# Router logits taken as eight more columns of the value and output projections, with the first normalisation on ScalarE

## The diff under test

- The value and output weights get eight more columns. For the values these are the router's weights less their mean over the rows, wgc; for the output they are the output projection times wgc, made once at the start. A row's logit, before it is divided by the second deviation, is then the value projection's extra column times the row's first deviation (kept in std1) plus the output projection's extra column: two small operations on DVE. The exponential takes the second deviation's inverse as its scale.
- The second normalisation on ScalarE, its four transposes, the copy out of the bank, the eight logit matmuls, the copy of the logits and their transpose go.
- The first normalisation moves from DVE to ScalarE, as a scale and an offset; GpSimd makes the offset and the deviation by three more small operations.
- The two halves of the values and of the output projection lie in two banks, M1 and M2; the turned input has two buffers and is copied out at the end of the step before; the transposes of the next group lie between the two value halves.
- Routing is one step earlier, so there are 21 steps, and the slot stores of two groups share a step at the start and at the end.

```diff
-AHEAD = 6
+AHEAD = 5
...
-        wh = [sb(f"wh{m}", [P, KC, D], F32R) for m in range(4)]
-        wl = [sb(f"wl{m}", [P, KC, D], F32R) for m in range(4)]
-        wgs = sb("wgs", [P, KC, 32], F32)
-        lgs = sb("lgs", [GB * 32, S], F32)
+        wh = [sb(f"wh{m}", [P, KC, D + E * (m // 2)], F32R) for m in range(4)]
+        wl = [sb(f"wl{m}", [P, KC, D + E * (m // 2)], F32R) for m in range(4)]
+        wgs = sb("wgs", [P, KC, E], F32)
+        wgc = sb("wgc", [P, KC, E], F32)
+        meanw = sb("meanw", [P, P], F32)
+        xg = sb("xg", [P, NB, E], F32)
+        std1 = sb("std1", [P, NB], F32)
+        lg = sb("lg", [P, GB, E], F32)
...
-        rs1 = sb("rs1", [P, GB], F32)
+        factors1 = sb("factors1", [P, 4, GB], F32)
+        rs1, mm1, mr1, minus = (factors1[:, q, :] for q in range(4))
         xn = sb("xn", [P, GB, D], F32)
-        xth = sb("xth", [P, KC, GT], F32R)
-        xtl = sb("xtl", [P, KC, GT], F32R)
+        xth = [sb(f"xth{i}", [P, KC, GT], F32R) for i in range(2)]
+        xtl = [sb(f"xtl{i}", [P, KC, GT], F32R) for i in range(2)]
...
+        def value_bank(b):
+
+            return (bM1, bM2)[b]
...
+            def factors(g):
+
+                wait(pool, v_ve1, g.times(1, 1))
+                wait(pool, a_xn, g.times(1))
+                pool.tensor_tensor(rs1[:, :], ve1[:, :], halfneg[:, 0:GB], ALU.pow).then_inc(p_rs1, 1)
+                if g.off == 0:
+                    pool.wait_ge(v_minus, 1)
+                pool.tensor_tensor(mm1[:, :], mv1[:, :, 0], minus[:, :], ALU.mult).then_inc(p_mm1, 1)
+                wait(pool, p_rs1, g.times(1, 1))
+                wait(pool, p_mm1, g.times(1, 1))
+                pool.tensor_tensor(mr1[:, :], mm1[:, :], rs1[:, :], ALU.mult).then_inc(p_mr1, 1)
+                pool.tensor_tensor(std1[:, GB * g.off:GB * (g.off + 1)], ve1[:, :], rs1[:, :], ALU.mult).then_inc(p_sd1, 1)
...
+            STORES = {i: (i - 6,) for i in range(8, NG + 4)}
+            STORES[7], STORES[NG + 4] = (0, 1), (NG - 2, NG - 1)
...
-                    if g and s == (0 if i < 2 else 5):
-                        wait(pool, v_ve1, g.times(1, 1))
-                        pool.tensor_tensor(rs1[:, :], ve1[:, :], halfneg[:, 0:GB], ALU.pow).then_inc(p_rs1, 1)
+                    if g and s == (0 if i < 2 else 4):
+                        factors(g)
                     g = group(n, i - 4)
                     if g and s == 7:
                         wait(pool, v_ve2, g.times(1, 1))
-                        if g.off == 0:
-                            pool.wait_ge(v_minus, 1)
-                        pool.tensor_tensor(mm2[:, :], h[:, GB * g.off:GB * (g.off + 1), D + 1], minus[:, 0:GB], ALU.mult
-                                           ).then_inc(p_mm2, 1)
                         pool.tensor_tensor(h[:, GB * g.off:GB * (g.off + 1), D + 2], ve2[:, :], halfneg[:, 0:GB], ALU.pow
                                            ).then_inc(p_rs2, 1)
-                        wait(pool, p_rs2, g.times(1, 1))
-                        wait(pool, p_mm2, g.times(1, 1))
...
+                    if s in (5, 7):
+                        for g in STORES.get(i, ()):
+                            store_slots(group(n, g), s // 6)
...
+            def norm1(g):
+                wait(act, p_mr1, g.times(1, 1))
+                for b in range(GB):
+                    last = act.activation(xn[:, b, :], h[:, GB * g.off + b, 0:D], ACT.Identity,
+                                          bias=mr1[:, b:b + 1], scale=rs1[:, b:b + 1])
+                last.then_inc(a_xn, 1)
+
             for m in range(4):
+                if m == 1:
+                    norm1(group(0, 0))
...
-                def second_norm(g):
-
...
+                def heads_of(g, b):
+
+                    act.activation(va[g.slot][:, b, :, 0:DK], value_bank(b)[:, 0:D].rearrange("p (h d) -> p h d", d=DK),
+                                   ACT.Copy)
+                    act.activation(xg[:, GB * g.off + b, :], value_bank(b)[:, D:D + E], ACT.Copy).then_inc(a_V[b], 1)
+
+                g0, g2, g3, g4, g5, nxt = (group(n, i - k) for k in (0, 2, 3, 4, 5, -1))
+
+                if i == 0:
+                    from_bank(xth[0], bM0, pe_T, g0, a_xth)
+                    spread_rows()
+                if i < 2:
+                    norm1(nxt)
+                scores(0)
+                if g5:
+                    wait(act, v_dl, g5.times(1, 1))
+                    wait(act, p_rs2, g5.times(1, 1))
                     for b in range(GB):
-                        row = h[:, GB * g.off + b, :]
-                        last = act.activation(xn2[:, b, :], row[:, 0:D], ACT.Identity, bias=mr2[:, b:b + 1],
-                                              scale=row[:, D + 2:D + 3])
-                    last.then_inc(a_xn2, 1)
-
...
-                if g0:
-                    from_bank(xth, bM0, pe_T, g0, a_xth)
...
+                        last = act.activation(ex[:, b, :], dl[:, b, :], ACT.Exp,
+                                              scale=h[:, GB * g5.off + b, D + 2:D + 3])
+                    last.then_inc(a_ex, 1)
 
                 values(g4, 1)
-                if g5 and not final(g5):
-                    second_norm(g5)
...
+                scores(5)
                 values(g3, 0)
-                scores(5)
-                if g5:
...
+                if nxt and i > 1:
+                    norm1(nxt)
                 scores(6)
-                if g5:
-                    wait(act, pe_lg, g5.times(1, 1))
-                    act.activation(lgs[:, :], logit_bank(g5)[0:GB * 32, 0:S], ACT.Copy).then_inc(a_lg, 1)
                 scores(7)
-                if g4 and final(g4):
-                    second_norm(g4)
                 if g0:
 
-                    wait(act, pe_V, g0.times(1, 1))
                     wait(act, pe_PV, g0.back(RING - 1).times(UNITS))
-                    act.activation(va[g0.slot][:, :, :, 0:DK].rearrange("p b h d -> p (b h) d"),
-                                   bM1[:, :].rearrange("p (c d) -> p c d", d=DK), ACT.Copy).then_inc(a_V, 1)
+                    wait(act, pe_V, g0.times(GB, 1))
+                    heads_of(g0, 0)
+                if nxt:
+                    from_bank(xth[nxt.off % 2], bM0, pe_T, nxt, a_xth)
+                if g0:
+                    wait(act, pe_V, g0.times(GB, 2))
+                    heads_of(g0, 1)
...
+            for c in range(KC):
+                last = pe.matmul(bC[1][:, 0:E], meanw[:, :], wgs[:, c, :], start=(c == 0), stop=(c == KC - 1))
+            last.then_inc(pe_wg, 1)
...
+            pe.wait_ge(v_wg, 1)
+            for k in range(KC):
+                for c in range(KC):
+                    last = pe.matmul(bC[1][:, (1 + k) * E:(2 + k) * E], wraw[:, 3, c, k * P:(k + 1) * P], wgc[:, c, :],
+                                     start=(c == 0), stop=(c == KC - 1))
+            last.then_inc(pe_wg, 1)
...
+            def values_of(g, b):
+
+                passes(value_bank(b)[:, 0:D + E],
+                       [lambda k, t=t: t[:, k, b * S:(b + 1) * S] for t in (xth[g.off % 2], xtl[g.off % 2])],
+                       [lambda k, w=w: w[2][:, k, :] for w in (wh, wl)]).then_inc(pe_V, 1)
...
+                        wait(pe, v_base, g.back(5).times(1, 2))
+                        wait(pe, a_V[1], g.times(1))
+                        project(g, bM2, 1).then_inc(pe_K, 1)
                     if g and s == 7:
-                        wait(pe, v_h1, g.back(4).times(1, 1))
-                        wait(pe, a_V, g.times(1))
...
+                        wait(pe, v_lg, g.back(4).times(1, 1))
+                        wait(pe, a_V[0], g.times(1))
+                        if g.off == 0:
+                            pe.wait_ge(a_wg, 2)
+                            pe.wait_ge(v_wg, 3)
+                        values_of(g, 0)
+                    if g and g.off == 0 and s == 7:
+                        idle_work(bPV, 3)
+                    nxt = group(n, i + 1)
+                    if nxt and s == 7:
+                        wait(pe, a_xn, nxt.times(1, 1))
+                        wait(pe, v_qr, nxt.times(1))
+                        wait(pe, v_on, nxt.back(4).times(GB, 1))
+                        turn4(bM0, xn).then_inc(pe_T, 1)
                     if g and s == 7:
-                        if g.off == 1:
-                            idle_work(bPV, 3)
...
+                        wait(pe, a_V[1], g.times(1))
+                        wait(pe, a_nm, g.back(2).times(1, 1))
+                        wait(pe, a_k1, g.times(1, 1))
+                        wait(pe, v_kr, g.times(1, 1))
+                        values_of(g, 1)
...
+                        wait(pe, a_nm, g.times(1, 3) if group(n, i - 2) else NG)
                         for b in range(GB):
-                            last = passes(bM1[:, b * D:(b + 1) * D],
+                            last = passes(value_bank(b)[:, 0:D + E],
```

(167 more changed lines are left out.)

94 lines of the change are left out of this document (23 added, 71 removed).

## The computation

```python
h = take(weight, x)                               # [32, 128, 256]
h = h + attn(layernorm(h))                        # q, k, v, o: 256x256, 16 heads of 16, causal softmax
f = layernorm(h).reshape(4096, 256)
logits = f @ wg                                   # [4096, 8]
scores = softmax(logits); top1 = argmax(scores); combine_w = scores[top1]
rank = cumsum(one_hot(top1), axis=0)[top1] - 1    # place in the expert's queue
valid = rank < 641                                # int(4096 / 8 * 1.25) + 1
y = gelu(buf[e] @ W1[e] + b1[e]) @ W2[e] + b2[e]  # buf: the rows of f by expert and rank
out = h + where(valid, y[slot], 0) * combine_w
```

## The kernel as it stood

| what | us |
|---|---|
| time, median of 3 runs (lowest, highest) | 605.69 (605.39, 606.08) |
| profiled execution: its time, its span | 608.49, 606.7 |
| TensorE busy (share of the span) | 558.3 (92%) |
| DVE busy | 397.4 (66%) |
| ScalarE busy | 359.6 (59%) |
| GpSimd busy | 269.0 (44%) |

### Profiler output for the unedited kernel

How to read it: one execution, slowest core, us unless ns; L and a number is a source line. 1 busy time by engine, 2 the same in 40 slices (tenths; PEclk the granted TensorE clock), 3 DMA queues, 4 the chain that set the end, 5 groups by cost and what they waited for, 6 DMA issues and landing times.

```text
span 606.7 us, 14259 instructions
## 1 busy us (share of the span) xinstructions
PE 558.3 (92%) x5245; PEld 482.9 (80%) x5245; DVE 397.4 (66%) x1026; ACT 359.6 (59%) x758; POOL 269.0 (44%) x361
## 2 busy tenths in 40 slices
PE   6856899999999999999888899999999999999991
PEld 3645677877888787886554599999999999999990
DVE  7235478898889888887655575656665664756511
ACT  3313456767666666666563494849484858575720
POOL 6645668776676776765463102122121212120302
PEclk9978799999999999999899999999999999999996
DMA  3799967867677766764111610606051413320100
GB/s 108 197 265 265 268 216 232 271 190 227 207 225 227 226 188 204 206 206 140 37 36 62 195 52 13 204 19 197 26 188 31 160 55 100 117 75 4 32 3 29
DMA packets 44612, 86.53 MB, mean 143 GB/s; under 512 B 7614, under 2 KB 33779, under 8 KB 40896
## 3 DMA queue, kind: packets, MB, share of 16 engines
q1 hardware_dynamic: 37632, 72.83, 39.7%
q0 software_dynamic: 6144, 12.67, 6.9%
q10 hardware_dynamic: 768, 0.13, 0.1%
HBM read 52.64 MB, written 31.74 MB: 139 GB/s over the span
## 4 chain that ended last, share of the span: by engine, by line
PE 76%; DVE 8%; issue 5%; DMA 4%; POOL 3%; ACT 2%; SPq 1%; POOLq 0%; ACTq 0%; DVEq 0%
PE M L689 13%; PE S L1252 9%; PE PV L1269 9%; PE C L1252 9%; PE M L1269 9%; PE PV L843 6%; PE S L722 5%; PE C L735 4%; PE M L642 3%; PE M L704 2%; PE C L1219 2%; PE M L1207 1%; DMA ks<-k_parts 1%; PE M L798 1%; DVE mx L922 1%
## 5 line engine op out<-in xcount | busy, mean ns | idle before, releaser
L1130 POOL DMA_INDIRECT out_dram<-ys,xs x48 | 51.1, 1065 | 211.6 <-DVE ys L1321 201.8
L478 POOL TENSOR_SCALAR_AFFINE_SELECT pt<-pt 128x512 f32<-128x512 f32 x128 | 81.6, 641 | 58.9 <-ACT pt L536 57.0
L536 ACT ACTIVATE pt<-C 128x512 f32<-128x512 f32 x128 | 76.1, 596 | 49.1 <-PE C L735 46.8
L922 DVE TENSOR_REDUCE mx<-S 128x4 f32<-128x512 f32 x128 | 86.5, 681 | 7.9 <-issue 4.5
L1334 DVE TENSOR_TENSOR hl<-gl,hh 128x324 fp32r<-128x324 f32 x128 | 63.3, 496 | 39.0 <-ACT hh L1170 29.9
L722 PE MATMUL S<-ks,qs 128*128 128x128 bf16 x512 | 52.0, 227 | 11.6 <-issue 7.4
L1170 ACT ACTIVATE hh<-gl 128x324 fp32r<-128x324 f32 x128 | 60.9, 482 | 0.0
L722 PEld LDWEIGHTS S<-ks,qs 128*128 128x128 bf16 x512 | 30.4, 100 | 36.4 <-issue 32.2
L843 PE MATMUL PV<-pt,va 128*32 128x128 f32 x1024 | 54.8, 287 | 3.1 <-POOL pt L478 1.6
L735 PE MATMUL C<-qs,ks 97*128 97x128 bf16 x512 | 50.9, 222 | 1.1 <-DMA qs<-nm 1.1
L1321 DVE SCALAR_TENSOR_TENSOR ys<-C,xs 108x256 f32<-108x256 f32 x48 | 21.8, 481 | 40.2 <-PE C L1219 37.1
(11 more groups left out here) (180 smaller groups left out, 1671.5 us busy)
## 6 DMA issues: line engine op xcount, KB each, us to landing
w_raw<-in_L_ffn_W_dram SPq DMA_DIRECT2D x32, 512.0 KB, 7.4
qs<-q_parts SPq DMA_DIRECT2D x48, 256.0 KB
ks<-k_parts SPq DMA_DIRECT2D x48, 256.0 KB
q_parts<-qp SPq DMA_DIRECT2D x16, 384.0 KB
k_parts<-kp SPq DMA_DIRECT2D x16, 384.0 KB
rows_of_slots<-w_raw SPq DMA_DIRECT2D x6, 877.5 KB, 9.1
xs<-rows_of_slots SPq DMA_DIRECT2D x7, 658.1 KB
out_dram<-h SPq DMA_DIRECT2D x16, 256.0 KB, 6.6
```

The lines of the kernel that those rows point to most:

```text
L478: pool.affine_select(out=buf[:, :, :], in_=buf[:, :, :], compare_op=ALU.is_ge, fill=0.0, base=0, pattern=[[0, 4], [1, S]], channel_multipl ...
L536: act.activation(pt[u % 4][:, :, :], bC[u % 2][:, :].rearrange("p (j t) -> p j t", j=4), ACT.Exp, scale=SCALE).then_inc(a_exp, 1)
L922: dve.tensor_reduce(mx[g.slot][:, 4 * (u % QUADS):4 * (u % QUADS) + 4, u // QUADS], bS[u % 2][:, :].rearrange("p (j t) -> p j t", j=4), AX ...
L1130: pool.indirect_dma_start(out=outf, out_offset=bass.IndirectOffsetOnAxis(ap=xs[e.slot][:, j, D + 3:D + 4].bitcast(U32), axis=0), in_=ys[j] ...
```

## Timing with the edit

Run time went down by 1.2%.

The changed kernel takes 597.81 us (median of 4 runs, 596.02 to 598.62) against 605.54 us for the kernel before (602.47 to 606.08). The ratio is 0.9879 with a 95% interval of 0.9838 to 0.9919: it is faster, by 7.7 us where 17.5 were forecast, and lies at the slow end of the range of 580 to 598. The profiled executions differ by more, by 11.2 us (608.49 and 597.27), because the one of before lies 2.9 us over its median and the other 0.5 us under it.

A forecast was written before the change was run, and what follows sets the result against it. The prediction took TensorE to bound attention from 90 to 270 us. It summed 605.7 - 12 (eleven steps) - 3 (drain) - 4 (end) + 1 (start) = 588 us, range 580 to 598.

The forecast's parts named there:

- steps 4 to 15: Eleven attention steps, 90 to 270 us: net 1.1 us less TensorE work in each, 12 us together.
- Drain and end: After the full stretch: 3 us from the drain, 4 us between last residual sum and last slot store.
- start, up to step 4: Start of the pipeline: about 1 us lost, as the first normalisation waits for more GpSimd operations.
- From 90 to 270 us TensorE bounds the attention pipeline: Attention steps of 16.46 us: TensorE busy 178.84 of 180 us, so work taken from it comes off the time.
- The feared loop: Banks shared with keys and maxima: waits for ScalarE add 1.5 us in each of 16 steps, about 615 us; slower 0.06.
- DVE's load: Attention steps: DVE, busy 158.15 of 180 us, would be near 95% at 15.4 us a step; its waits could show on TensorE.

## Review

### Why the gain was less than half of the forecast

The kernel became faster, as forecast, and in its late steps for the reason given: the change takes work from TensorE, and where TensorE is full its time goes one to one into the steps. Steps 9 to 15 shrank from 16.46 to 15.44 us, 1.02 us each, where 1.1 were forecast. With transposes and matmuls put back on TensorE, 1.83 us of them in a step, these steps took 1.88 us more, and the kernel 616.95 us. The forecast read eight records of the trace as eight logit matmuls, where there are four; the time it took from them, 0.56 us, is right all the same.

The gain is 7.7 us (597.81 against 605.54) and not 17.5. The main cause is that TensorE did not bound the whole stretch that the forecast gave it: in the early steps GpSimd's indirect transfers did, and steps 4 to 15 gave 7.8 us of 12. Drain and end gave 4.5 us of 7, and a placement in ScalarE's order at the start cost 3.9 us that could be had back. The terms of the sum, beside what the two profiles show:

| term | forecast, us | by the profiles, us |
|---|---|---|
| start, up to step 4 | -1 | -1.4 |
| steps 4 to 15 | 12 | 7.8 |
| drain and end, to the experts' first matmul | 7 | 4.5 |
| behind it | 0 | 0.3 |
| sum | 18 | 11.2 |

The medians differ by 7.7 us and these two executions by 11.2. No trace shows in which stretch the other 3.5 us lie; so the start may have cost more than 1.4 us.

The step that failed first is "From 90 to 270 us TensorE bounds the attention pipeline", with its term of eleven steps of 1.1 us, 12 us. It took the stretch as one, by its mean. The steps up to step 8 didn't shrink with TensorE's work: they last 16.1 to 16.7 us in the changed kernel, so that all steps from 4 to 15 together gave 7.8 us. What holds the early ones is GpSimd's indirect transfers. With the later groups' rows loaded by SyncE instead, as many bytes but without the look-up by token, the steps from 4 to 7 took 15.44 us, the start came earlier, and the kernel took 588.58 us; with two more gathers issued in each of five late steps these rose from 15.44 to 16.1 to 16.75 us. It isn't the count alone: a step with two gathers, one right behind the other, took 16.14 us, the late ones with two slot stores apart from each other 15.44.

Two ways lead from the transfers to TensorE. The first is GpSimd's own order. On the chain of the changed kernel (the work that ended last, followed back), two gathers (L439) stand ahead of the second deviation's inverse (L508), for which ScalarE's exponential waits, and then DVE, from the sum (se) on:

```profile
91.80 1.02 POOL h L439
...
93.13 0.94 POOL h L439
94.08 0.65 POOL pt L491
94.73 0.73 POOL h L508
...
96.07 0.18 DVE se L1030
...
97.42 0.56 DVE pl L1046
...
98.01 0.60 DVE pm L1049
...
100.20 0.43 DVE on L954
```

TensorE waits for the divided outputs (on): three times up to 151 us, 1.7 us together. The second way lies inside DVE's operations on routing rows of 16 elements: pl and pm, here 0.56 and 0.60 us, take 0.18 us each in late steps. How that arises shows best in the step with four slot stores, at 145 us (start us, us, engine and line):

```profile
145.50 0.55 DVE L1043 TENSOR_TENSOR over<-cn,limit 128x16 f32<-128x16 f32 x1
146.08 0.63 DVE L1046 SCALAR_TENSOR_TENSOR pl<-over,cn 128x16 f32<-128x16 f32 x1
146.75 1.12 DVE L1049 TENSOR_TENSOR pm<-pl,oh 128x16 f32<-128x16 f32 x1
```

and this is what GpSimd does meanwhile:

```profile
145.03 0.98 POOL L417 DMA_INDIRECT rows_of_slots<-h,pos  x1 [0.30 <-issue]
146.01 1.82 POOL L491 TENSOR_SCALAR_AFFINE_SELECT pt<-pt 128x512 f32<-128x512 f32 x3
```

Each of DVE's three, with both inputs in SBUF, ends 0.04 us after an operation of GpSimd does: at 146.05 after the transfer, and at 146.71 and 147.87 after the first and the third of the selections that had queued behind it. The Trainium skill, SBUF — State Buffer, section "Who interferes with whom", says that a DVE instruction with two SBUF inputs contends with a GpSimd instruction that reads SBUF; the trace agrees for the selections (1.12 us against 0.18). Beside an indirect transfer it shows the same only late in the transfer: over, begun 0.47 us into it, took 0.55 us, and begun 0.27 us into others, at 97.22 and 113.64 us, 0.16 to 0.17. How much each of the two ways costs wasn't tested apart.

The second step that failed is "the start pays about 1 us: the first normalisation now waits for more GpSimd operations". By the profiles the start paid 1.4 us, so the size came out near, but by luck: the cost lay not in the longer chain but in what stands behind the normalisation in ScalarE's order. In the first two steps the next group's normalisation was put before the copy of this group's queries, so ready queries waited for GpSimd's gathers and factors: DVE began their remainder at 33.55 us in step 1. With only that order turned round, and the longer chain kept, it began at 29.40 us, step 4 came at 81.29 us (84.19 in the kernel before, 85.61 in the changed one), and the kernel took 593.87 us, 3.9 us less (0.9802 of the time before, 0.9754 to 0.985). With the normalisation back on DVE it took 593.45 us. So the move to ScalarE, as it was made, cost some 4 us, and its gain of 0.2 us in each late step doesn't pay for it.

The third is the drain and the end, 7 us in the sum: by the profiles they gave 4.5 (the lead grew from 6.4 us at step 15 to 10.8 at the experts' first matmul). Up to the last residual sum the lead grew by 2.5 us, where 3 were forecast; the way from there to the last store on the chain shrank by 3.0 us and not by 4; and 1.0 us was lost again, as filler matmuls, whose results nothing reads, came onto the chain. The forecast took no account of the clock here. In the changed kernel the granted clock was 0.80 of full speed from 281 to 306 us and 0.79 from 328 to 336, in the kernel before 0.81 from 293 to 302 us and 1.00 from there to 345. By these rows the lower level (1.2 GHz) took 5.0 us more of TensorE's full-speed time than before; that is an estimate of the most it can have cost, as TensorE waited for others in part of it. This was read from the traces, and no run isolated it.

The feared loop, in which the second value half and the output projection wait for ScalarE at the banks that they share with keys and maxima, didn't appear: TensorE was busy 107.87 of 108 us from 151 to 259 us. DVE's load, given as what could shrink the gain, was rightly named (95% in the early steps and in the late ones), but its share doesn't tell the two apart; it holds the early steps by what it waits for and by waiting inside its operations.

### What to carry to other kernels

Divide a stretch before multiplying a saving by its steps: a mean of 99% busy hid the first steps, which had another limit. In the kernel before, TensorE was idle 1.2 us from 90 to 135 us and not at all from there to 270, and a count of another engine's costly operations in each step points to the place. When an operation moves to another engine, ask what already stands behind its new place in that engine's order and whether it is ready earlier than the operation's own input; at the start of a pipeline one such place cost 3.9 us. In a trace, an operation of 16 elements that takes 1.1 us in one step and 0.18 in the others is waiting inside its own record.

### What the hardware showed that was not expected

DVE operations whose two inputs lie in SBUF took 0.46 to 1.14 us instead of 0.18 beside the end of GpSimd's indirect transfers and beside the selections behind them, and this shows as busy time, not as idle. A full-float32 matmul is two records in the trace (four logit matmuls are eight), so that counts of instructions on the chain are not counts of matmuls.
